# Row copies of layer 0 dealt by a table, and layer 1's table copied by DMA within SBUF

## What was changed

Three parts.

1. `fill` in layer 0 goes by a table, `DEALT`, with the number of ScalarE and of VectorE chunks for each of the 16 steps: ScalarE 22 of 32, VectorE 10, none in step 15, and in each step ScalarE's first. Layer 1 keeps its rule.
2. `flush` loads one number; the place in the counts is worked out in registers from it and the step. `bases` and the cast that filled its second half are gone, and `base_i` is a plain row.
3. `keep_table` issues two DMAs from `sums` to `table_t` (2 x 128 rows of 22952 bytes) on ScalarE's queue at hop 15 of batch 23, which is step 390 again, behind a new wait for the additions of all 391 groups. `ended` waits for both.

```diff
-KEEP = 5
+KEEP = 2
+DEALT = ((1, 0), (1, 0), (1, 1), (2, 1), (2, 1), (1, 1), (2, 1), (1, 1), (2, 1), (2, 1), (1, 1), (2, 0), (1, 1), (2, 0), (1, 0), (0, 0))
...
-        bases = sb("bases", [1, GROUPS, 2], I32)
-        base_i = bases[:, :, 0]
+        base_i = sb("base_i", [1, GROUPS], I32)
...
-                        dve.tensor_copy(bases[:, :, 1], ahead).then_inc(flag_ok, 1)
...
-            def filler(n):
+            def fillers(k):
 
                 if layer == 0:
-                    return dve if n % 2 == 1 else act
-                return dve if n % 8 in (1, 4, 6) else act
+                    return [act] * DEALT[k][0] + [dve] * DEALT[k][1]
+                return [dve if n % 8 in (1, 4, 6) else act for n in range(k * cols, (k + 1) * cols)]
+
+            def chunks_of(eng):
+
+                by = [e for k in range(PACE) for e in fillers(k)]
+                assert own is None or len(by) == cols * CHUNKS
+                return [n for n in range(len(by)) if by[n] is eng]
+
+            def chunks_at(k):
+
+                before = sum(len(fillers(m)) for m in range(k))
+                return range(before, before + len(fillers(k)))
...
-                for n in range(k % PACE * cols, (k % PACE + 1) * cols):
-                    if filler(n) is not eng:
+                for n in chunks_at(k % PACE):
+                    if n not in chunks_of(eng):
                         continue
...
             def flush(i, k):
-                several = 2 if counts is not None else 1
-                places = nc.values_load_multi_w_load_instructions(
-                    bases[0:1, bass.ds(se.item(i, k), 1), 0:several].rearrange("a g t -> a (g t)"), engines=[dve.engine],
-                    min_val=0, max_val=N, skip_runtime_bounds_check_because="the bases are those of nodes or N")[1]
-                first = places[0]
+                first, = nc.values_load_multi_w_load_instructions(
+                    base_i[0:1, bass.ds(se.item(i, k), 1)], engines=[dve.engine], min_val=0, max_val=N,
+                    skip_runtime_bounds_check_because="the bases are those of nodes or N")[1]
                 if counts is not None:
-                    place = nc.s_assert_within(places[1], 0, COUNTS - WINDOW, skip_runtime_bounds_check_because=
+                    moves = (k - READY) // PACE + 1
+                    place = nc.s_assert_within(first - ((i + moves) * GROUP - PAD), 0, COUNTS - WINDOW, skip_runtime_bounds_check_because=
...
-                    own["kept"] = (filled_act, filled_dve)
+                    own["kept"], own["added"] = (filled_act, filled_dve), add_ok
...
-            def keep_table(n):
-
-                def stage(i, k):
-                    if not is_loop(i) and k == BATCHES - 2:
-                        filled_act, filled_dve = own["kept"]
-                        act.wait_ge(filled_act, (OWN_GROUPS - OWN_FROM[0]) * COLS[0])
-                        act.wait_ge(filled_dve, (OWN_GROUPS - OWN_FROM[0]) * COLS[0])
-                        act.wait_ge(c["init"], BATCHES - 2)
-                        ends = first_node(BATCHES - 2)
+            def keep_table(i, k):
+
+                if not is_loop(i) and k == BATCHES - 2:
+                    filled_act, filled_dve = own["kept"]
+                    act.wait_ge(filled_act, (OWN_GROUPS - OWN_FROM[0]) * COLS[0])
+                    act.wait_ge(filled_dve, (OWN_GROUPS - OWN_FROM[0]) * COLS[0])
+                    act.wait_ge(own["added"], GROUPS)
+                    act.wait_ge(c["init"], BATCHES - 2)
+                    ends = first_node(BATCHES - 2)
+                    for n in range(KEEP):
                         lo, hi = (ends * at // KEEP for at in (n, n + 1))
-                        act.copy(table_t[:, lo:hi], sums[:, lo:hi])
-
-                return stage
+                        act.dma_start(table_t[:, lo:hi], sums[:, lo:hi]).then_inc(c["kept"], 16)
...
                 sp.wait_ge(c["u_out"], 16 * BATCHES)
+                if keep:
+                    sp.wait_ge(c["kept"], 16 * KEEP)
...
-                        (10, gelu), (13, self_loop)] + ([(10 + n, keep_table(n)) for n in range(KEEP)] if keep else []),
+                        (10, gelu), (13, self_loop)] + ([(HOPS + 1, keep_table)] if keep else []),
```

More of the change, by code:

```diff
@@ L569, in conditions @@
                         dve.wait_ge(small_ev, QUADS + 2)
-                        dve.wait_ge(flag_ok, 6)
+                        dve.wait_ge(flag_ok, 5)
                         dve.tensor_scalar(span_i[:], flags[:, 0:1], float(WINDOW), None, ALU.add).then_inc(flag_ok, 1)
@@ L576, in conditions @@
                                           ).then_inc(flag_ok, 1)
-                        dve.wait_ge(flag_ok, 10)
+                        dve.wait_ge(flag_ok, 9)
                         dve.tensor_scalar(choice[:, 0:1], span_i[:], WINDOW.bit_length() - 1, None,
@@ L580, in conditions @@
                         dve.tensor_tensor(flags[:, 6:7], flags[:, 2:3], flags[:, 3:4], ALU.mult).then_inc(flag_ok, 1)
-                        dve.wait_ge(flag_ok, 12)
+                        dve.wait_ge(flag_ok, 11)
                         dve.tensor_tensor(choice[:, 1:2], flags[:, 6:7], flags[:, 5:6], ALU.mult).then_inc(flag_ok, 1)
@@ L771, in fill @@
                 turn, filled = (turn_fill_act, filled_act) if eng is act else (turn_fill_dve, filled_dve)
-                for n in range(k % PACE * cols, (k % PACE + 1) * cols):
-                    if filler(n) is not eng:
+                for n in chunks_at(k % PACE):
+                    if n not in chunks_of(eng):
                         continue
-                    c, mine = n // CHUNKS, [o for o in range(cols * CHUNKS) if filler(o) is eng and o // CHUNKS == n // CHUNKS]
+                    c, mine = n // CHUNKS, [o for o in chunks_of(eng) if o // CHUNKS == n // CHUNKS]
                     if n == mine[0]:
@@ L1030, in node_stages_0 @@
                                                "h", "t1", "t2", "s", "x1", "x1_out", "nrm", "ng", "gelu", "u",
-                                               "u_out", "u_t", "init", "zero", "moved")}
+                                               "u_out", "u_t", "init", "zero", "moved", "kept")}
             norm = [normalise(ph, sem, n) for n in range(3)]
```

## The computation

```python
# layer 0
msg = relu(concat([x[src], edge_attr]) @ W_msg + b_msg)
summed, counts = segment_sum(msg, dst), segment_sum(1, dst)
h = concat([x, summed / max(counts, 1)]) @ W_upd + b_upd
x1 = layernorm(x + relu(layernorm(h) * gamma + beta + x))
# layer 1
u = gelu(layernorm(x1) * g1 + b1) * rsqrt(deg)            # times W_conv
agg = segment_sum(u[src], dst) + u                        # then * rsqrt(deg)
f = gelu(gelu(layernorm(x1 + agg @ W_conv + b_conv) @ W1 + b1) @ W2 + b2)
out = layernorm(x1 + x1 + f)
```

## Baseline

| | |
|---|---|
| runs of the kernel | 3835.48 us median of 3 (3832.91 to 3840.51) |
| the profiled execution | 3842.95 us, its span 3840.8 us |
| busy share | PE 67%, PEld 60%, DVE 60%, ACT 56%, POOL 73% |
| layer 0's gathers | from 79.4 us to 1943.1 us |
| layer 1's gathers | from 1994.0 us to 3801.3 us |
| granted TensorE clock, whole span | 0.69 |

### Profiler output for the unedited kernel

How to read it: one execution, slowest core, us unless ns; L and a number is a source line. 1 busy time by engine, 2 the same in 40 slices (tenths; PEclk the granted TensorE clock), 3 DMA queues, 4 the chain that set the end, 5 groups by cost and what they waited for, 6 DMA issues and landing times. The chain is left out here.

```text
span 3840.8 us, 118327 instructions
## 1 busy us (share of the span) xinstructions
PE 2561.4 (67%) x15435; PEld 2305.8 (60%) x15435; DVE 2316.6 (60%) x12843; ACT 2155.6 (56%) x13023; POOL 2785.8 (73%) x2950
## 2 busy tenths in 40 slices
PE   7877877787777777777755566556556556555655
PEld 6777777676676767677744455445445444444544
DVE  5666666666666667666654555555555555555553
ACT  5455555555545555455555656666666665666662
POOL 4777777777777777777737777777777777777774
PEclk9877777778877877778765555556555555655656
DMA  6444444444444444444422222222222222222221
GB/s 217 120 116 118 125 118 115 112 117 128 111 114 116 124 117 113 115 120 122 117 61 57 64 61 61 67 60 61 65 62 61 64 64 61 62 66 61 61 66 41
DMA packets 190978, 353.67 MB, mean 92 GB/s; under 512 B 62195, under 2 KB 70262, under 8 KB 190085
## 3 DMA queue, kind: packets, MB, share of 16 engines
q0 software_dynamic: 94080, 192.86, 19.9%
q10 hardware_dynamic: 58982, 104.88, 9.5%
q1 hardware_dynamic: 37028, 48.43, 3.8%
HBM read 320.27 MB, written 25.66 MB: 90 GB/s over the span
## 5 line engine op out<-in xcount | busy, mean ns | idle before, releaser
L699 POOL DMA_INDIRECT got<-table,both_idx x2908 | 2752.0, 946 | 999.9 <-issue 827.6
L791 ACT COPY both_cols_t<-table_t 128x1 f32 x10624 | 1132.6, 187 | 529.5 <-issue 502.5
L870 PE MATMUL both_window<-both_hot,got 128*128 128x64 f32 x3128 | 688.9, 396 | 763.6 <-issue 461.4
L791 DVE COPY both_cols_t<-table_t 128x1 f32 x7552 | 879.4, 153 | 479.1 <-issue 475.9
L870 PEld LDWEIGHTS both_window<-both_hot,got 128*128 128x128 f32 x3128 | 641.1, 304 | 833.1 <-issue 535.9
L845 PE MATMUL both_ps_p<-wm,both_eaT 128*128 128x128 f32 x3128 | 545.8, 328 | 73.0 <-ACT both_cols_t L791 67.7
L845 PEld LDWEIGHTS both_ps_p<-wm,both_eaT 128*128 128x128 f32 x3128 | 504.2, 242 | 79.4 <-ACT both_cols_t L791 67.9
L913 DVE TENSOR_TENSOR sums<-both_window,sums 128x64 f32 x782 | 175.8, 225 | 593.3 <-issue 299.9
L870 PE MATMUL both_window<-both_hot,both_msg 128*128 128x64 f32 x3128 | 489.8, 311 | 65.6 <-issue 63.3
L870 PEld LDWEIGHTS both_window<-both_hot,both_msg 128*128 128x128 f32 x3128 | 484.9, 236 | 71.7 <-issue 68.8
L824 ACT ACTIVATE both_msg<-both_msg 128x512 f32<-128x512 f32 x391 | 246.3, 630 | 416.3 <-DVE both_msg L898 409.3
(11 more groups left out here) (167 smaller groups left out, 2227.5 us busy)
## 6 DMA issues: line engine op xcount, KB each, us to landing
both_ea<-in_edge_attr ACTq DMA_DIRECT2D x390, 256.0 KB
both_single<-table SPq DMA_DIRECT2D x5888, 0.5 KB
got<-table,both_idx POOLq DMA_INDIRECT x2908
xb<-in_x SPq DMA_DIRECT2D x24, 256.0 KB, 7.3
table<-shared SPq DMA_DIRECT2D x24, 256.0 KB, 4.7
both_xb<-in_x SPq DMA_DIRECT2D x24, 256.0 KB
x_dram<-both_x SPq DMA_DIRECT2D x24, 256.0 KB
table<-both_u SPq DMA_DIRECT2D x24, 256.0 KB
```

Of the source, the lines that this page charges most:

```text
L699: pool.indirect_dma_start(out=got[:, s, j, :], out_offset=None, in_=table, in_offset=bass.IndirectOffsetOnAxis(ap=idx[:, s, j:j + 1], axis ...
L791: copied = act.copy(to, row_of) if eng is act else dve.tensor_copy(to, row_of)
L870: last = pe.matmul(win_sum[k % 2], rows, hot[:, k % 4, j, :], start=(j == 0), stop=(j == J - 1))
```

## Expected

The prediction took layer 0 as bound by the ScalarE, TensorE and VectorE chain, 2.2 us a period slower than the gathers. 33.9 + 12.5 - 0.7 = 45.7 us off the 3835.48 median gave 3789.8 us, range 3780 to 3806.

## Measured

Run time went down by 1.2%.

| | before | after |
|---|---|---|
| runs of the kernel, median | 3837.99 us (3832.91 to 3840.53, 4 runs) | 3793.08 us (3786.64 to 3794.14, 4 runs) |
| the profiled execution | 3842.95 us, span 3840.8 us | 3786.64 us, span 3784.7 us |
| layer 0's gathers, first to last start | 1863.7 us | 1826.1 us |
| last gather of layer 0 to first of layer 1 | 50.9 us | 38.2 us |
| layer 1's gathers, first to last start | 1807.3 us | 1803.0 us |

The ratio is 0.9881 with an interval of [0.9864, 0.9898]: 1.2% faster, by 44.9 us of the medians (forecast: 45.7). The median is 3.3 us above the forecast.

The account below looks back on a forecast made before the run.

Parts of the forecast that it names:

- the chain of the other engines: ScalarE, TensorE and VectorE in layer 0: 78.5 us a period of 16 groups, against 76.3 for GpSimd's gathers.
- Dealing: Layer 0's chunk copies: VectorE -9 us, ScalarE +4.4, net -4.6 us a period, making the chain 73.9 us.
- the jump: The loop's jump between periods, idling VectorE 3.27 us and ScalarE 3.75; said to mostly overlap TensorE's last-step wait.
- The flush: VectorE's register load in layer 0, 0.23 us shorter, up to 3 us a period; booked 0 since the gathers decide.
- Layer 0's gathers: GpSimd's 1463 gathers in layer 0 lose 33.9 us against layer 1's pace; all 33.9 booked as gain.
- The lag: End of layer 0: last relu behind last gather falls from 16.5 to 4 us, gain 12.5.
- The transfer: The table's 5.88 MB by DMA at the end of layer 0: 17.5 us, hidden; booked 0, bounds 0 and +4.
- (a): Rival: the chain only keeps step with the gathers, waits go but the lag stays, 3801.6 us; chance 0.12.
- (c): Rival: the table's transfer is slow, 3794 us at half rate, 3829 at a quarter; chance 0.09, of which 0.03 slower.
- (d): Rival: the wait only moves to middle steps' index copies and GpSimd still loses 34 us, 3835 us; chance 0.05.
- (b): Rival: ScalarE becomes the bound through its added middle-step chunks, +37 us to 3872 us; chance 0.05.
- (e): Rival: the gathers themselves get faster by 6 ns each, 9 us in all, 3781 us; chance 0.01.

Follow-up runs that it names:

- c_before: The kernel before with one gathered column less in every group of layer 0: chain's period 78.55 us, device time 3840.28 us, output not the reference's.
- c_deal: The kernel before with the dealing table alone and one gathered column less per group of layer 0: period 72.93 us, device time 3706.69 us.
- c_lastused: c_deal with one of ScalarE's chunks moved from step 13 to step 15: period 72.76 us, device time 3718.40 us.
- c_lastfree: c_before with 16 chunks for each engine but none in step 15, both engines' two going to step 5: period 78.49 us, device time 3827.64 us.
- e_after: The whole changed kernel run once more in another session: median 3794.19 us, ratio 0.9883 to the kernel before.
- d_table: The kernel before with only the two DMAs for layer 1's table: median 3835.31 us, ratio 1.0.
- e_dealflush: The changed kernel with the table still copied in five pieces on ScalarE instead of by DMAs: median 3794.44 us, ratio 0.9885 to the kernel before.
- c_after: The whole changed kernel with one gathered column less in every group of layer 0: period 72.83 us, device time 3696.68 us.
- d_flush: The kernel before with only the one-number flush: median 3784.83 us, ratio 0.9866 to the kernel before.

## Review

### Why the prediction was right, and where a term was off

**What bounded.** Right: the chain of the other engines was 2.2 us a period slower than the gathers. c_before shows it directly, at 78.55 us without the gathers that were to hide it.

**Dealing.** Booked -4.6 us a period (VectorE -9, ScalarE +4.4), measured -5.6, within the bounds of both terms. The split can't be read off a trace strictly, since ScalarE's chunks also move its own relus. Taking the mean intervals between successive relus in c_before and c_deal over the same 14 periods, the steps that shrank add up to -10.4 us and those that grew to +4.8. That the last step's wait adds nothing to the cost was right: c_lastused shows it with the new dealing, and c_lastfree agrees with the old one. That it is the jump which covers it was not tested.

**The flush.** Right beside the dealing (0.1 us), yet the reason given for booking 0 hid what matters: by itself it shortens the chain by 3.4 us, a little above the bound of 3, passes the 2.2 and brings everything. The load did shrink as read from layer 1, here in layer 0 (ns min/median/max, beside the 538 of the earlier trace rows), and the gap from VectorE's chunk to its flush went from 0.72 to 0.47 us:

```profile
L912 DVEq TENSOR_LOAD <-base_i x16: 304/311/611, 1004.7 to 1074.8; - x16
```

**Layer 0's gathers.** Booked 33.9, at one pace 33.5 (before and e_after).

**The lag.** Booked from 16.5 to 4 and 0.7 for the issues, 11.8 net; measured 12.8 between the layers, where the last relu comes 3.6 us behind the last gather. It is the floor of 2.5 us plus the issues. I had kept 1.5 us above the floor for the chain of normalisations in the last groups, which costs nothing. The issues were mis-sized the other way, 1.2 us instead of 0.7: two on ScalarE take 0.6 each, where SyncE's 0.33 had been my row.

**The transfer.** Booked 17.5 us, hidden; took about 19, hidden with some 8 us to the store of u. Its rate of 287 to 313 GB/s is under the 335 of my row and far under the 435 that the Trainium skill (DMA: Bandwidth & Descriptors, "Where 436 GB/s comes from") gives as the limit, at a DMA share of 1.06.

**The rivals.** (a) didn't come, as the lag fell; (c) and (d) not either: no barrier waits on the transfer and no index copy makes GpSimd wait. (b) holds in some middle steps only. (e) seemed to come in the profile of after, 944 ns in place of 947, but d_table and c_before have 944 with all of VectorE's old copies and e_after has 947 with the new dealing. By the lock that the Trainium skill (SBUF — State Buffer, "SBUF: two separate sides") states, fewer VectorE copies should speed the gathers; these runs show no such link.

**The number.** That the medians give 44.9 for a booked 45.7 is in part luck. At one pace the gain is 48.6 us: layer 0's gathers came 0.4 under the sum, the lag 1.0 over it, and 2.2 us at both ends were not booked. By their times, the four runs of before are two at each pace (3832.91 and 3835.48, 3840.51 and 3840.53) and three of the four of after are at the slower one, which takes some 4 us off the difference of the medians and puts after 3.3 us above its forecast.

### What to carry to other kernels

When two streams run nearly in step, ask by how much the slower must improve to change places, and stop there: the first of several edits that passes the threshold takes the whole gain, and the others show nothing, however real. To know a chain's own pace, take work away from the stream that might hide it; one such kernel (3840 us still, with 383 gathers fewer) tells more than any busy share. A wait that appears every period is worth filling or emptying on purpose before work is spent on it: one of 45 us in total was worth nothing, and emptying another of 62 us brought nothing.

### What the runs showed of the hardware

- **Two paces of the gathers**, 944 and 947 ns (median), each for a whole execution and in the same kernel (944 in the profile of after, 947 in that of e_after), and by the device times on the same chip too; it is 8 us of 3790.
- **A DMA within SBUF** of rows of 22952 bytes ran at 287 to 313 GB/s with the DMA engines at a share of 0.95 to 1.06. The normalisations beside it took no harm: from the last relu to layer 1's first gather it is 33.5 us in e_after with it, and 33.5 in e_dealflush without.
- **A register load** on VectorE of one number takes 0.31 us and of two 0.54. Sixteen such differences a period, 3.7 us, came back nearly whole as 3.4 us of the chain's period.
- **TensorE's granted clock rose with the dealing.** Windows from 79 to 1780 us, c_before, c_after and c_lastfree (columns as in the earlier trace rows):

```profile
79.00:1780.00 1701.00, 1311.86 (x9242) 1231.28 (x9240) 1130.99 (x5723) 897.78 (x4063) 930.05 (x986) 0.78 0.37 104
```

```profile
79.00:1780.00 1701.00, 1311.66 (x10020) 1230.14 (x10020) 1129.38 (x5121) 1063.93 (x5508) 1005.60 (x1067) 0.86 0.40 113
```

```profile
79.00:1780.00 1701.00, 1237.80 (x9276) 1157.23 (x9276) 1138.76 (x5743) 904.59 (x4074) 934.31 (x989) 0.83 0.37 104
```

In c_after TensorE is busy for the same 1312 us as in c_before and gets 8% more matrix instructions done, at a granted clock of 0.86 instead of 0.78. Is that what the dealing gave? c_lastfree speaks against it: it keeps 16 and 16 chunks, was granted 0.83, TensorE is busy for 74 us less, and its period is that of c_before (78.49 and 78.55 us). A higher mean clock alone brought nothing. In which steps of a period the clock counts wasn't told apart.

The clock shows once more in the stretch from the last gather of layer 0 to layer 1, which d_flush did in 33.2 us and e_dealflush in 35.7 by their idle time on GpSimd. The same work in windows of d_flush and of e_dealflush:

```profile
1905.00:1938.00 33.00, 8.91 (x62) 7.70 (x60) 18.54 (x78) 12.35 (x18) 1.23 (x2) 0.67 0.06 20
```

```profile
1905.00:1941.00 36.00, 11.52 (x54) 10.05 (x52) 18.67 (x79) 9.44 (x19) 0.94 (x1) 0.50 0.05 18
```

d_flush was granted 0.67 there, the upper level (1.00, 2.4 GHz) in the ten us behind the last gather and near 0.50 after them, and e_dealflush 0.50, the lower one, throughout; TensorE was busy for 2.6 us less. It fits the 2.5 us, but no run tested it by itself.
